# A decoder layer on one core: norms, gating and router moved in the engines' instruction orders, and the rounding of six output-projection weights moved to ScalarE

## The diff under test

Nothing is added to or left out of the computation. In heads 13 to 15, the silu of norm 1, norm 2, the turns of y and of the normed x, the logits and the routing are placed earlier in the engines' orders. The turn of the first half's expert weights stands ahead of `gate_up(0, 1)`, that of the second half ahead of `gate_up` of step 5 instead of behind that of step 6. ScalarE, not the queue of SyncE, issues the stores of the expert weights. The feed-forward weights' third and fourth staging buffers lie in `dt` and `dtu` and are loaded at head 13. In the loop, heads 2 to 7 (counted from 0) have the rounding of the next head's output-projection weights on ScalarE.

```diff
 # staging buffers and SyncE
-        gu_raw = [wqk_raw[:, :], wv_raw[:, :], prob_flat[:, 0:CH], prob_flat[:, CH:2 * CH]]
+        gu_raw = [wqk_raw[:, :], wv_raw[:, :], dt[:, 0, 0:CH], dt[:, 1, 0:CH]]
...
+                    sp.wait_ge(da_done, STATES)
+                    sp.wait_ge(dbu_done, STATES)
+                    for n in (2, 3):
+                        load_gate_up(n)
+                        load_down(n)
...
-            store_weights(0)
 # GpSimd
-                past_turn(p, i)
-                split_wo(a + 1, 1 - i)
+                if first:
+                    past_turn(p, i)
+                    split_wo(a + 1, 1 - i)
+                else:
+                    lo_part(wo_raw[:, :], wo_hi[1 - i], wo_lo[1 - i], wo_act, wo_s, a - 1)
...
                     split_down(0, True)
+                    split_gate_up(2, True)
+                    split_gate_up(3, True)
                 else:
                     past_turn(p, i)
+                    if a == 14:
+                        norm_scale(1, 0)
...
+            norm_scale(2, 1)
             sum_part(2 * STATES - 2)
-            pool.wait_ge(out_proj, NT)
 # ScalarE
+                    if a == 15:
+                        copy_logits(0)
                     for b in range(BATCH):
                         hi(pT_hi[:, b, :], gb + pt + b, base + pt + b + 1, cols=3 * P)
...
+                        act.wait_ge(ld_wo, 16 * (2 * p + i + 2))
+                        act.activation(wo_hi[1 - i], wo_raw[:, :], ACT.Copy).then_inc(wo_act, 1)
                     if a == 15:
-                        hi_x2(0)
+                        route_exps(0)
...
+                    if a == 13:
+                        norm1_silu(0)
+                    elif a == 14:
+                        norm2(0)
                     if nxt:
                         exps(PRE_ATTN + PAIR_UNITS * p + HALF_UNITS * i + S_U)
+                        if a == 13:
+                            norm1_x1(0)
+                        elif a == 14:
+                            hi_x2(0)
                         normalise(2 * p + i + 1)
...
-                if p == 6:
-                    norm1(0)
-            copy_logits(0)
             make_da(1, 1, STATES - 1, 2 * STATES - 1)
-            route_exps(0)
-            silu_gate(0, True)
+            silu_gate(0, 0, True)
             copy_groups(0)          # now also issues the two stores to w_blocks
+            silu_gate(0, 1, True)
+            norm1_silu(1)
+            norm1_x1(1)
 # VectorE
+                        if a == 15:
+                            route_shares(0)
                         times_c(0, j, loads)
                     if a == 14:
-                        gating(0)
-                    elif a == 15:
-                        lo_x2(0)
+                        stats(1, 0, turned)
...
+                    if a == 15:
+                        scan(1, j + 1)
+                        route_top(0)
+                        times_c(s + 1, j + 1, loads)
...
+                            if a == 14:
+                                lo_x2(0)
                             scan(0, j + 2)
...
+                if tail and p == 6:
+                    gating(0)
...
-            route_top(0)
-            for c in range(NC):
-                hidden(0, c, True)
             stats(0, 1, out_proj)
+            hidden(0, 0, True)
+            scan(0, 2 * STATES - 2)
+            hidden(0, 1, True)
+            times_c_of(2 * STATES - 2)
             scan(1, 2 * STATES - 1)
 # TensorE
-                    if tail and a == 15:
-                        turn_x2(0)
+                    if tail and a == 14:
+                        turn_y(0)
+                    elif tail and a == 15:
+                        logits(0)
                     for b in range(BATCH):
...
                         turn_probs(gb + pt + b, b)
+                    if tail and a == 15:
+                        turn_logits(0)
...
                     out_projection(here, 0 if half is None else half, 0, False)
+                    if tail and a == 14:
+                        turn_x2(0)
...
+            turn_weights(0)
             gate_up(0, 1)
             gate_up(1, 0)
-            turn_weights(0)
-            gate_up(1, 1)
             pe.wait_ge(groups_d, 1)
             open_acc(0, DK)
+            gate_up(1, 1)
             for step in range(2, FULL0):
                 down(step - 2)
-                if step == 5:
+                if step == 3:
+                    turn_y(1)
+                elif step == 4:
+                    logits(1)
+                elif step == 5:
+                    turn_weights(1)
+                gate_up(step, 0)
+                if step == 4:
                     turn_logits(1)
-                elif step == 7:
+                elif step == 6:
                     pe.wait_ge(groups_d, 2)
                     open_acc(DK, 2 * DK)
-                for c in range(NC):
-                    gate_up(step, c)
-                if step == 2:
-                    turn_y(1)
-                elif step == 3:
+                gate_up(step, 1)
+                if step == 3:
                     turn_x2(1)
-                elif step == 4:
-                    logits(1)
-                elif step == 6:
-                    turn_weights(1)
```

More of the change, by code:

```diff
@@ L200, in decoder_layer @@
         h_hi, h_lo = [q_hi, k_hi], [q_lo, k_lo]
-        prob_flat = prob[:, :, :].rearrange("p b s -> p (b s)")
-        gu_raw = [wqk_raw[:, :], wv_raw[:, :], prob_flat[:, 0:CH], prob_flat[:, CH:2 * CH]]
-        dn_raw = [wo_raw[:, :], inw[:, :], prob_flat[:, 2 * CH:2 * CH + D], prob_flat[:, 2 * CH + D:]]
+        gu_raw = [wqk_raw[:, :], wv_raw[:, :], dt[:, 0, 0:CH], dt[:, 1, 0:CH]]
+        dn_raw = [wo_raw[:, :], inw[:, :], dtu[:, 0, 0:D], dtu[:, 1, 0:D]]
         gu_hi, gu_lo = wqk_hi, wqk_lo
@@ L273, in decoder_layer @@
         ld_w = [sem("ld_w0"), sem("ld_w1")]
-        wqk_act = sem("wqk_act")
+        wqk_act, wo_act = sem("wqk_act"), sem("wo_act")
         gu_act, dn_act = sem("gu_act"), sem("dn_act")
@@ L341, in raw_free @@
                 return n - 3 if n < 2 * FULL0 + 2 else n - 1
[L343 to L348, removed]
             def load_weights(step):
@@ L401, in _ @@
             load_down(0)
-            sp.wait_ge(filled, PRE_UNITS + PAIR_UNITS * (PAIRS - 1) + HALF_UNITS + BATCH)
-            for n in (2, 3):
+            for n in (4, 5, 6, 7):
                 load_gate_up(n)
+            for n in (4, 5):
                 load_down(n)
-            for n in (4, 5):
-                load_gate_up(n)
-            store_weights(0)
             for step in range(2):
                 load_weights(step)
-            for n in (4, 5):
+            for n in (6, 7):
                 load_down(n)
-            for step in range(3, STEPS):
+            for step in range(4, STEPS):
                 for n in loads_of(step):
                     load_gate_up(n)
-                if step - 1 == HALF_STEPS:
-                    store_weights(1)
-                load_weights(step - 1)
+                load_weights(step - 2)
                 for n in loads_of(step):
                     load_down(n)
-            load_weights(STEPS - 1)
+            for step in (STEPS - 2, STEPS - 1):
+                load_weights(step)
             for t in range(NT):
@@ L499, in split_wo @@
                 pool.wait_ge(ld_wo, 16 * (k + 1))
-                split(wo_raw[:, :], wo_hi[slot], wo_lo[slot], wo_h, wo_s, k + 1)
+                split(wo_raw[:, :], wo_hi[slot], wo_lo[slot], wo_h, wo_s, k + 1 if k < 3 else k - 5)
             def split_wv(k, slot):
@@ L595, in tail_head @@
                     split_gate_up(1, True)
-                    norm_scale(1, 0)
                 sum_part(2 * a - 1)
@@ L603, in tail_head @@
                     split_down(1, True)
-                    split_gate_up(2, True)
-                    split_gate_up(3, True)
             def past_turn_last():
@@ L672, in _ @@
                 if step == 2:
-                    norm_scale(2, 1)
                     sum_part(2 * STATES - 1)
@@ L833, in pair_act @@
                         make_da(0, 0, 2, 2)
-                    if a == 14:
-                        norm2(0)
                 if not last:
@@ L844, in normed, with norm1_silu, norm1_x1 @@
                 act.activation(dst, src, func, scale=rstd[:, t:t + 1], bias=nbias[:, t:t + 1]).then_inc(done, 1)
-            def norm1(half):
+            def norm1_silu(half):
                 for t in range(4 * half, 4 * half + 4):
                     normed(2 * half, t, acc_t[:, t, :], silu_x1(t), ACT.Silu, silu_z)
+            def norm1_x1(half):
                 for t in range(4 * half, 4 * half + 4):
@@ L876, in copy_groups, with silu_gate @@
                    .then_inc(groups_d, 1)
-            def silu_gate(step, first=False):
-                for c in range(NC):
[L880 to L884, removed]
+                s = slice(half * CH, (half + 1) * CH)
```

(63 more changed lines are left out.)

## The computation

```python
x = layernorm(x + attention(x))          # 16 heads of 128, causal, softmax
x = layernorm(x + mamba(ctx, gate=x))    # 256 channels, 16 states; y = (scan + D*u) * silu(x)
x = layernorm(x + ffn(x))
# ffn: logits = x @ router_w.T; w = top 4 of softmax(logits) of 16 experts
#      sum_e w_e * (silu(x @ gate_e.T) * (x @ up_e.T)) @ down_e.T        # width 176 each
#      + sigmoid(x @ se_gate.T) * shared(x)                               # width 704
```

## Where the time went without the edit

| what | before |
|---|---|
| time, median of 3 | 681.51 us |
| profiled execution: time | 683.63 us |
| profiled execution: span | 681.8 us |
| granted TensorE clock, mean | 0.938 |
| busy: TensorE / weight load | 586.9 us (86%) / 514.5 us (75%) |
| busy: VectorE / ScalarE / GpSimd | 428.4 (63%) / 377.3 (55%) / 420.4 us (62%) |
| chain that ended last: TensorE, VectorE, ScalarE, DMA | 55%, 18%, 11%, 6% |

### Its profile

One profiled execution on the slowest core, in us unless ns is written; L12 is line 12 of the kernel. 1 busy time (PEld: TensorE's weight loads), 2 busy tenths in 40 slices (PEclk: granted clock), 3 DMA queues, 4 the chain that ended last, 5 costly groups with the idle time before them and its releaser, 6 DMA issues.

```text
span 681.8 us, 10909 instructions
## 1 busy us (share of the span) xinstructions
PE 586.9 (86%) x3588; PEld 514.5 (75%) x3588; DVE 428.4 (63%) x829; ACT 377.3 (55%) x878; POOL 420.4 (62%) x360
## 2 busy tenths in 40 slices
PE   6789839999999897998978574799689999999995
PEld 3648738888888887888877563688578888888884
DVE  4647768989979698786876594554144444333334
ACT  5489645878777685676858553446164222222222
POOL 5805397737656569565451675488198666666662
PEclk9789788999999999999978798799979999999998
DMA  6042036555736645465363254741464444444421
GB/s 221 1 139 55 1 93 147 134 129 115 158 81 149 160 118 131 127 152 148 74 155 81 71 138 91 223 145 49 127 194 134 110 114 109 111 111 109 110 51 62
DMA packets 40003, 78.84 MB, mean 116 GB/s; under 512 B 4532, under 2 KB 13116, under 8 KB 39708
## 3 DMA queue, kind: packets, MB, share of 16 engines
q1 hardware_dynamic: 35356, 61.58, 31.9%
q0 software_dynamic: 4608, 16.78, 12.6%
HBM read 59.47 MB, written 2.10 MB: 90 GB/s over the span
## 4 chain that ended last, share of the span: by engine, by line
PE 55%; DVE 18%; ACT 11%; issue 7%; DMA 6%; POOL 2%; SPq 1%; POOLq 0%; ACTq 0%; DVEq 0%
PE ring L1291 13%; PE ring L1292 12%; PE ring L1293 12%; PE acc L1291 4%; PE acc L1292 4%; PE acc L1293 4%; DVE state L1034 4%; DVE stage L1042 3%; ACT prob L746 2%; ACT prob L744 2%; DMA y<-stage 2%; PE ring L1343 2%; DMA w_blocks<-w_groups 1%; ACT prob L737 1%; DVE dtu L960 1%
## 5 line engine op out<-in xcount | busy, mean ns | idle before, releaser
L1225 DVE TENSOR_TENSOR over_v_hi<-over_pT_hi,ring 128x512 f32<-128x512 f32 x56 | 38.4, 687 | 114.6 <-PE ring L1293 105.5
L1291 PE MATMUL ring<-xT_hi,wqk_hi 128*128 128x512 f32 x208 | 86.5, 416 | 26.4 <-DVE v_lo L980 19.7
L483 POOL TENSOR_TENSOR dbu<-dtu,bc 128x1024 f32<-128x1024 f32 x32 | 79.3, 2478 | 38.1 <-DVE state L1034 38.0
L1292 PE MATMUL ring<-xT_lo,wqk_hi 128*128 128x512 f32 x208 | 84.0, 404 | 0.0
L1293 PE MATMUL ring<-xT_hi,wqk_lo 128*128 128x512 f32 x208 | 83.5, 401 | 0.0
L1034 DVE TENSOR_TENSOR_SCAN state<-da,dbu 128x1024 f32<-128x1024 f32 x32 | 77.4, 2419 | 1.8 <-POOL dbu L483 1.8
L884 ACT ACTIVATE over_pT_hi<-ring 128x512 f32<-128x512 f32 x56 | 33.0, 597 | 80.1 <-PE ring L1293 80.0
L1291 PEld LDWEIGHTS ring<-xT_hi,wqk_hi 128*128 128x128 f32 x208 | 41.0, 197 | 38.9 <-DVE v_lo L980 14.8
L1233 DVE TENSOR_TENSOR over_v_hi<-over_v_hi,over_v_lo 128x512 f32<-128x512 f32 x56 | 54.5, 977 | 19.3 <-DMA over_v_lo<-w_blocks 16.0
L1291 PE MATMUL ring<-xT_hi,over_u 128*128 128x512 f32 x144 | 59.5, 413 | 7.4 <-DVE over_v_hi L1225 3.8
L642 POOL TENSOR_TENSOR q_lo<-over_v_hi,q_hi 128x512 fp32r<-128x512 f32 x28 | 35.9, 1289 | 43.7 <-ACT q_hi L891 42.5
(11 more groups left out here) (207 smaller groups left out, 1991.7 us busy)
## 6 DMA issues: line engine op xcount, KB each, us to landing
bc<-bc_dram SPq DMA_DIRECT2D x64, 256.0 KB, 4.6
y<-stage POOLq DMA_DIRECT2D x32, 512.0 KB, 7.0
over_v_lo<-w_blocks SPq DMA_DIRECT2D x16, 512.0 KB
over_v_lo<-w_blocks SPq DMA_DIRECT2D x24, 256.0 KB
wqk_raw<-in_wqk SPq DMA_DIRECT2D x18, 256.0 KB, 3.0
wv_raw<-in_wf SPq DMA_DIRECT2D x14, 256.0 KB, 2.6
wqk_raw<-in_wf SPq DMA_DIRECT2D x14, 256.0 KB, 2.6
prob<-in_wf SPq DMA_DIRECT2D x12, 256.0 KB, 3.2
```

The source lines that it names most:

```text
L483: pool.tensor_tensor(dbu[:, s % 2, :].rearrange("p (m t) -> p m t", t=CH), dtu[:, :, half * CH:(half + 1) * CH], b_all[:, s, :].unsqueeze( ...
L1225: dve.tensor_tensor(hid[:, s], silu_g[:, s], bank(3 + 2 * c), ALU.mult).then_inc(hid_d, 1)
L1291: pe.matmul(dst, lhs[0], rhs[0], start=start and n == 0, stop=False, skip_group_check=True)
L1292: pe.matmul(dst, lhs[0], rhs[1], start=False, stop=False, skip_group_check=True)
```

## A guess before measuring

From head 13 on, two chains of waits, one per half of the tokens, were taken to bound the kernel. Terms 10 + 9.2 + 2 + 3 - 3 = 21 us took 681.5 to about 661 us, range 653 to 670.

## Measured

New time over old: 0.9707, so faster.

The changed kernel took 663.66 us (median of 4 runs, 660.70 to 664.73) against 683.07 us (4 runs): a ratio of 0.9707, 95% interval 0.9659 to 0.9755. It is faster by 19.4 us; 20.5 us were forecast, from the 681.51 us of 3 runs.

What follows compares the result with a forecast made beforehand.

Steps and rivals of the forecast that it cites:

- The first half's early turn of the expert weights: Ahead of the first half's first down projection: turn placed before three gate-up parts, 6 us of waiting stay of 16.1, 10 us won.
- The wait for the first hidden product: TensorE's 3.8 us wait in the first half, counted among the 16.1 us of idle time of which 6 us stay.
- Heads 13 to 15: First norm's scaling on ScalarE, ahead of the next head's q, moves partly under the scores' wait: 3 us won.
- The clock: Second half: some 2 us more come back because TensorE doesn't restart at the lower clock.
- The second half: Turn three steps ahead of its first down projection: 25 us cover the chain and the 9.2 us idle go.
- new waits in steps 3 to 5: The second half's earlier norm and router moves put new waits into these steps, about 3 us lost.
- Rounding the output weights on ScalarE in the loop: In the loop: near zero effect, as GpSimd isn't the limit there.
- The way to slower that the prediction named: Early turn of y and statistics in head 14 hold VectorE, router repeats it: over 24 us, 686 us; slower 0.03.

## Looking back

### Why the prediction was right on the time, and which of its terms were off

The prediction gave 661 us (653 to 670) and the kernel took 663.66. The main cause is the one that it named: TensorE stood idle in two chains, one for each half of the tokens, and the moved norms, gating, router and turns of the expert weights let other work of TensorE fill them. With the first half's moves undone alone the kernel took 678.47 us, with the second half's undone alone 672.21 us: 14.8 and 8.5 us. Together that is 23.3 us, 3.9 more than the 19.4 us gained in all; about 2 of these the loop lost (below), and the rest stays open. SyncE's new order of loads and the new staging buffers stayed in both kernels; what they do alone was not measured.

- **The first half's early turn of the expert weights was priced at 10 us**, as the 16.1 us of two waits (12.3 us ahead of the first down projection, 3.8 us for the first hidden product) less 6 us that stay. With only that turn put back behind the gate-up of step 1, the kernel took 671.82 us, so it is worth 8.2 us, give or take 3. But the two waits fell only to 11.5 us, 6.4 and 5.1. The turn is worth more than that difference because the moves in heads 13 to 15 brought TensorE there earlier: with the turn put back the waits are 14.7 and 7.2 us.

  The wait for the first hidden product, which the prediction took as won, grew from 3.8 to 5.1 us. VectorE now takes the statistics of the second half's norm 1 ahead of that product, and waited in them for GpSimd. VectorE, then GpSimd (start us, us):

```profile
403.37 0.16 DVE L1171 SCALAR_TENSOR_TENSOR nbias<-mv,rstd 128x4 f32<-128x4 f32 x1 [3.08 <-POOL rstd L633]
```

```profile
402.30 1.04 POOL L633 TENSOR_TENSOR rstd<-veps,mhalf 128x4 f32<-128x4 f32 x1
```

  Ahead of the first down projection the prediction let 6 us of waiting stay because the way through DRAM is long. A wait of 6.4 us did stay, but that way is only part of the reason. The turn comes at 395.7 us, and the 18.4 us that the chain takes when it is bare (measured with the turn put back) would have let the down projection start at about 414.1 us, 1.5 us after TensorE was free for it. It started at 419.0: GpSimd took up the subtraction for it only behind the subtraction for the next weights and the last sum of the state scans. The rows of ScalarE and GpSimd after the change show the rounded tile waiting (start us, us):

```profile
413.29 0.63 ACT L903 ACTIVATE q_hi<-over_v_hi 128x512 fp32r<-128x512 f32 x1 [1.45 <-DVE over_v_hi L1249]
```

```profile
413.80 1.72 POOL L628 TENSOR_TENSOR wqk_lo<-wqk_raw,wqk_hi 128x512 fp32r<-128x512 f32 x1
415.48 1.26 POOL L628 TENSOR_TENSOR wqk_lo<-wv_raw,wqk_hi 128x512 fp32r<-128x512 f32 x1
416.69 0.88 POOL L484 DMA_DIRECT2D y<-stage  x1
417.33 2.77 POOL L639 TENSOR_TENSOR q_lo<-over_v_hi,q_hi 128x512 fp32r<-128x512 f32 x2
```

  The first tile is rounded at 413.9 us and taken up at 417.3. With that subtraction put first, the wait shrank to 3.3 us and the kernel still became slower, 667.71 us: the subtraction that was pushed back frees the staging buffers for SyncE's loads, and the expert weights of step 2 are loaded behind them.

- **Heads 13 to 15 were priced at 3 us, and this is probably the term that was mis-sized most: they brought about 6.6** (14.8 for the whole first half, less the 8.2 of the turn). The traces point the same way: from head 13's first scan to the wait for the first hidden product 62.8 us passed before and 54.9 after. The prediction saw the 5.0 us of the first norm on ScalarE, and left out the 7.2 us for which TensorE stood ahead of the turn of the normed x in head 15, until ScalarE had done the softmax's scaling and norm 2. In the changed kernel norm 2 stands ahead of the softmax and that turn, at 378.0 us, follows head 14's out projection without a wait.

- **The clock was priced for the second half alone, at 2 us, and no row gave that size.** The granted clock (1.00 is 2.4 GHz, 0.50 is 1.2 GHz) falls after a long stop: in the kernel before it was 0.52 in the 6 us behind the second half's 9.2 us wait. In the changed kernel that down projection starts at 479.5 us without a wait, at a clock of 1.00. Before, then after (stretch us, busy us of TensorE, its weight loads, VectorE, ScalarE, GpSimd; granted clock; DMA):

```profile
496.00:502.00 6.00, 4.76 (x23) 4.79 (x24) 4.25 (x4) 3.65 (x9) 6.00 (x6) 0.52 0.61 204
```

```profile
480.00:490.00 10.00, 10.00 (x64) 9.04 (x64) 4.15 (x6) 5.57 (x11) 8.29 (x9) 1.00 0.63 178
```

  From the first down projection to the end the same 1342 matmuls took 233.8 us before and 232.1 after, so 1.7 us came back there. More came back where the prediction had counted nothing: from head 13's first scan to the first down projection the same 347 matmuls took 58.3 us before and 54.2 after, 4.1 us less. These are no further gain but part of the 14.8 us of the first half. In the 30 us that hold head 15's 7.2 us wait the granted clock was 0.83, and the turn behind that wait took 1.97 us; in the changed kernel it is 1.00, and that turn takes 1.04 us. Before, then after:

```profile
370.00:400.00 30.00, 22.22 (x152) 20.15 (x150) 21.90 (x48) 19.48 (x48) 17.38 (x14) 0.83 0.39 98
```

```profile
370.00:400.00 30.00, 24.05 (x172) 21.05 (x171) 28.15 (x70) 21.58 (x53) 25.07 (x20) 1.00 0.43 106
```

- **The second half was priced at the 9.2 us for which TensorE stood ahead of its first down projection and 2 us of clock, less 3 us of new waits in steps 3 to 5: 8.2.** It brought 8.5. The wait is gone, as the turn of the weights now comes 23.4 us ahead of that projection (25 were forecast); the new waits are 1.3 us for y and 1.1 us for the router.

- **Rounding the output weights on ScalarE in the loop was priced at zero, because GpSimd wasn't the limit there.** The traces show a loss of about 2 us (228.8 and 229.0 us from the fourth scan to head 13 with GpSimd rounding, 230.9 to 232.3 with ScalarE). GpSimd's time was not what counted: another of its operations now meets a state scan, and TensorE waits for what VectorE does behind that scan (0.6 us before, 3.1 after, 110 to 262 us). With that rounding put back on GpSimd the kernel took 661.98 us; against 663.66 this is within the spread of the runs, so by time alone it stays open whether this part of the change costs anything.

- **The way to slower that the prediction named, early turns and router moves that hold VectorE and TensorE, did not come true in its size**, which was over 24 us: the new waits of that kind are 1.7 us for head 14's scores, 1.5 us for the first half's weights, 1.3 us for x, 1.3 us for y and 1.1 us for the second half's weights.

That ScalarE's queue now issues the store of the weights gained nothing that shows, though no kernel with this alone was run: the store took 4.93 us to land on SyncE's queue before and 5.43 us on ScalarE's (with the turn put back, where both ends are seen). The Trainium skill, DMA: Bandwidth & Descriptors, "Issuing engines are not separate DMA queues", says that the queues share the same 16 DMA engines and that spreading saves issue time alone. By that rule the landing time stays, and the trace agrees within 0.5 us.

### What to carry to other kernels

A wait at the head of an in-order engine is worth what other work of the same engine can be put ahead of it: price it by the bare chain (here 18.4 us from the turn of the weights to the first use) less the work that is moved in between, and then look for whose order holds the end once the chain is short; here it was GpSimd's. List every wait in the stretch that the change touches, not only those at its end: the 7.2 us in head 15 were in the list of waits and not in the sum, and neither were the 4.1 us that the higher clock gave back in that stretch. And before something is put first on the engine that holds the end, follow what the things behind it release, a staging buffer and a queue of loads in this case.

### What the runs showed of the hardware that was not expected

A GpSimd operation that starts during a state scan of VectorE is stretched by the scan. After the change, VectorE and then GpSimd (start us, us):

```profile
390.14 2.37 DVE L1047 TENSOR_TENSOR_SCAN state<-da,dbu 128x1024 f32<-128x1024 f32 x1
```

```profile
390.45 2.60 POOL L446 TENSOR_TENSOR wo_lo<-wo_raw,wo_hi 128x256 fp32r<-128x256 f32 x1
...
401.62 0.73 POOL L446 TENSOR_TENSOR wo_lo<-inw,wo_hi 128x256 fp32r<-128x256 f32 x1
```

The same subtraction of 128 x 256 takes 0.73 us with no scan beside it and 2.60 us when it starts 0.3 us after one; it ends 0.5 us after the scan's end. The Trainium skill, SBUF — State Buffer, "SBUF: two separate sides", says that GpSimd and a VectorE operation with two SBUF inputs lock a port pair against each other for a whole instruction; the trace agrees. It also works the other way. In the loop of the changed kernel the subtraction for the output weights starts at 170.38 us, 0.26 us ahead of a scan, and takes 1.01 us; the scan takes 2.90 us, where the next one, at 178.00 us with only a DMA issue of GpSimd beside it, takes 2.27. In the kernel before, the rounding stood there (2.72 us beside a scan of 2.43), and the subtraction came after the scan's end, 0.73 us. The other two pairs of heads in the loop show the same. The value weights changed places too: their rounding met the scan before, their subtraction meets it now, and the mean of the rounding fell from 2176 to 912 ns (110 to 262 us) while that of the subtraction grew from 1289 to 2678.

So taking an operation away from GpSimd changed which of its operations meet the scan, and most of what that cost is the 0.5 us by which one scan of each pair of heads grew. That the subtraction beside it is the cause is read from these start times; no kernel with that subtraction alone moved was run.
